# VectorE's program of a four-layer graph network, written out without loops

## The chip, the cores and the metric

The kernel runs on one core of a Trainium2 chip. The metric is the device time of one execution in microseconds (us); of the kernel before it is 8950.29 us, the median of 3 runs (8949.95 to 8952.88). One further execution was recorded by the hardware profiler. All rows below come from that one.

## The reference

A graph has 6250 nodes with 128 features each and 100000 directed edges (`src`, `dst`, sorted by `dst`). Four layers follow each other, each of the form `x = x + layer(relu(layernorm(x)))`:

```python
# layer 0: one weight per edge, then a sum over the edges that leave a node
fsum = sum(tanh(scaled * Wf1 + bf1) @ Wf2 + bf2) * cut          # per edge
agg  = segment_sum(x[dst] * fsum, src);  out = batchnorm(softplus(agg @ Wi1 + bi1) @ Wi2 + bi2)
# layer 1: two graph-attention steps with one head
logit = leaky_relu(a_src[src] + a_dst[dst]);  alpha = softmax of logit over the edges of one dst
out   = layernorm(x + segment_sum(h[src] * alpha, dst) + bias)
# layer 2: a message network on [node, edge_attr_64, global], summed by dst, then a node network
msg   = relu([x[src], edge_attr, g] @ Wm1.T + bm1) @ Wm2.T + bm2
# layer 3: one graph-attention step with eight heads of 16 features
```

## The kernel before, in words

The kernel is written in raw form: each engine (TensorE, VectorE, ScalarE, GpSimd, SyncE) has its own program, and the programs meet only through semaphores. There is no scheduler and no pool of buffers; the order of each engine's instructions is the order in which its program is written. `looped(eng, n, body)` (L87 to L92) runs the first turn ahead of the loop and the rest in it, and `each_half` (L1475) writes the first and the last round of a pass out and loops over those between them.

**Setup** sorts the edges into tiles of 128 edges. VectorE counts the edges of each of 50 groups of source nodes (`count_round`, L609), and then gives every edge its slot. For that the edges lie in seven chunks of 112 columns (`CH`), and for each chunk VectorE makes 25 turns of `slot_round` (L652): two comparisons of the keys with a group number (`equal_to`, L669), four running counts (`running_count`, L673), two copies of the counts' last column (`carry_on`, L678), two products with the mask (`mask`, L681) and two additions into the slots (`gather_slots`, L684). These are twelve engine instructions. Each of the five steps waits for the one before it, on a semaphore whose value goes up by twelve a turn, and the last step has a wait between its two instructions. Then `slot_rows` (L694) turns the chunk's slots into row numbers and raises `chunk_ready`.

Chunk 0 (`helped`) shares its products and additions with GpSimd (L433) and is looped five turns at a time. Chunks 1 to 6 stand in a loop over chunks (L728) around a loop over turns (L729). As soon as a chunk is ready, ScalarE copies its records and row numbers into two small buffers in turn (L561, L563), and GpSimd writes them to the table `edge_records` by indirect DMAs, one for each column (L445). VectorE waits for none of these scatters: while GpSimd scatters chunk c, VectorE already works on chunk c + 1.

**Passes.** Afterwards the edges are worked through in 104 halves of eight tiles, once for each layer step: `layer0_dst_pass` (gathers by `dst`, scatters messages, L1322), `layer0_src_pass` (14 rounds of eight halves, its messages read in order, summed by `src`), `gat_pass` three times (gathers L1467, sums on TensorE L1138, additions on VectorE L1153 and L1154) and `mlp_pass`. Sums of a tile go to the node tile that it belongs to, so VectorE reads eight addresses from a table in SBUF for each half (L1111; L1427 in the source pass), and adds TensorE's sums there. Between the passes dense work on the nodes is already written out without loops.

The change touches VectorE's program only. The programs of the four other engines keep their loops.

## Time and profile before

| | us |
|---|---|
| median of 3 runs | 8950.29 (8949.95 to 8952.88) |
| the profiled execution | 8953.66 |
| its span, first to last instruction | 8951.9 |
| setup to the end of its last scatter | 0 to 1770 |
| `layer0_dst_pass`, `layer0_src_pass` | 1770 to 3110, 3110 to 3349 |
| first and second `gat_pass` | 3458 to 4724, 4796 to 6062 |
| `mlp_pass`, third `gat_pass` | 6156 to 7448, 7609 to 8926 |

The profiled execution took 3.37 us more than the median, and 1.8 us of it lie around its span. What is left between the stages is dense work on the nodes. Over the whole span TensorE's matmuls are busy 37%, VectorE 36%, ScalarE 19% and GpSimd 55%; no engine is full, and each share is a mean over stages that differ. A busy share counts engine instructions alone: register operations, branches and semaphore instructions of a sequencer are not in it. They do show where one line of the kernel is asked for: "DVEq" there is VectorE's sequencer.

### The profile page before, as it was taken

The page shows a single profiled execution, that of the slowest core. Times are in us where ns is not written, and L with a number is a line of the kernel's source. Part 1 is how long each engine was busy: PE and PEld are TensorE (multiplying, and loading weights), DVE is VectorE, ACT ScalarE, POOL GpSimd, SP SyncE. Part 2 cuts the span into 40 slices and gives each one's busy share as a digit, 9 for nine tenths or more (in the row PEclk, how much of TensorE's full clock was granted, in tenths as well). Part 3 has the DMA queues.
Part 4 walks back from the last instruction along what each step waited for, and adds up shares of the span by engine and source line. Part 5 has one row for each costly group of instructions (what it writes and reads, how often), then busy time and mean ns, then how long its engine had stood idle before and what let it go on. Part 6 is the DMA issues. An engine that isn't in the chain of part 4 may idle for free. (4 is left out here: it accounts for less than half of the span.)

```text
span 8951.9 us, 88298 instructions
## 1 busy us (share of the span) xinstructions
PE 3287.6 (37%) x17453; PEld 2892.4 (32%) x17454; DVE 3203.2 (36%) x9795; ACT 1669.7 (19%) x4197; POOL 4932.2 (55%) x5158
## 2 busy tenths in 40 slices
PE   4000000033333394343443343433555656334433
PEld 2000000033333383333332333333555554333333
DVE  8434333322222264222225222225222226433334
ACT  6000000011111183222222222222111113000000
POOL 3444444566656663666663666663666661666664
PEclk9555555566666696656556655556666667555555
DMA  5222222133333372333332333332333331333333
GB/s 201 72 73 74 74 74 74 61 128 124 128 126 124 121 247 82 109 108 110 111 106 86 107 108 114 108 106 75 109 109 111 110 110 34 114 108 108 108 108 93
DMA packets 509663, 951.16 MB, mean 106 GB/s; under 512 B 204459, under 2 KB 240795, under 8 KB 509464
## 3 DMA queue, kind: packets, MB, share of 16 engines
q1 hardware_dynamic: 351448, 646.06, 21.6%
q0 software_dynamic: 158144, 304.31, 12.2%
q8 instruction: 26, 0.43, 0.0%
q14 instruction: 45, 0.37, 0.0%
HBM read 678.22 MB, written 275.17 MB: 107 GB/s over the span
## 5 line engine op out<-in xcount | busy, mean ns | idle before, releaser
L1467 POOL DMA_INDIRECT edge_buf<-node_table,ixr x1664 | 1571.1, 944 | 1054.0 <-issue 463.9
L1467 POOL DMA_INDIRECT Y<-node_table,ixr x1664 | 1569.9, 943 | 957.4 <-issue 515.9
L1154 DVE TENSOR_TENSOR ACC<-ACC,bank 128x129 f32 (+1 forms) x3328 | 973.5, 293 | 2714.1 <-remote 1844.3
L445 POOL DMA_INDIRECT edge_records<-edge_buf x782 | 763.7, 977 | 801.2 <-ACT edge_buf L563 484.1
L1322 POOL DMA_INDIRECT layer_messages<-edge_buf,ixr x832 | 809.0, 972 | 541.5 <-DVE edge_buf L1227 293.4
L1633 PE MATMUL bank<-adc,turned_buf 128*128 x2496 | 323.8, 194 | 1731.1 <-issue 1313.7
L1138 PE MATMUL bank<-Y 128*128 128x129 f32 (+1 forms) x3328 | 750.0, 400 | 519.5 <-issue 374.2
L1138 PE MATMUL bank<-edge_buf,Y 128*128 128x129 f32 (+1 forms) x3328 | 770.3, 410 | 407.2 <-issue 327.1
L1633 PEld LDWEIGHTS bank<-adc,turned_buf 128*128 128x128 bf16 x2496 | 248.9, 104 | 1936.8 <-issue 1885.8
L1138 PEld LDWEIGHTS bank<-Y 128*128 128x128 f32 x3328 | 677.4, 301 | 518.0 <-issue 423.8
L1138 PEld LDWEIGHTS bank<-edge_buf,Y 128*128 128x128 f32 x3328 | 697.2, 310 | 396.0 <-issue 336.2
L1270 PE MATMUL bank<-ident,Y 128*128 128x128 f32 x832 | 204.0, 427 | 942.9 <-DVE Y L1104 867.4
L494 PE MATMUL bank<-Y,H 128*128 128x2 f32 (+1 forms) x6 | 1.4, 358 | 1418.9 <-DVEq L744 1418.9
L1270 PEld LDWEIGHTS bank<-ident,Y 128*128 128x128 f32 x832 | 162.8, 223 | 967.5 <-issue 808.9
L494 PEld LDWEIGHTS bank<-Y,H 128*128 128x128 f32 x6 | 1.4, 325 | 1419.1 <-issue 1419.1
L1227 DVE TENSOR_TENSOR edge_buf<-bank,XI 128x512 f32<-128x512 f32 x208 | 134.0, 686 | 854.5 <-DMA Y<-in_src_dram 583.3
L1282 PE MATMUL bank<-H,Y 128*128 x1664 | 331.1, 383 | 9.6 <-DVEq L1232 9.6
L1282 PEld LDWEIGHTS bank<-H,Y 128*128 128x128 f32 x1664 | 329.1, 302 | 9.8 <-issue 9.8
L1310 ACT COPY Y<-bank 128x512 f32<-128x512 f32 x208 | 123.8, 595 | 1098.6 <-DMA Y<-in_src_dram 766.9
L1711 ACT COPY turned_buf<-bank 64x512 f32<-64x512 f32 x208 | 110.2, 578 | 932.9 <-remote 634.8
L1752 PE MATMUL bank<-wmbT,turned_buf 64*128 64x128 f32 x1664 | 277.7, 331 | 1.1 <-ACT turned_buf L1711 0.7
L561 ACT COPY edge_buf<-ACC 128x70 f32 (+1 forms) x56 | 14.8, 264 | 1384.3 <-DMA edge_records<-edge_buf 707.1
(300 smaller groups left out, 5481.3 us busy)
## 6 DMA issues: line engine op xcount, KB each, us to landing
Y<-onehots SPq DMA_DIRECT2D x416, 512.0 KB
turned_buf<-onehots_turned SPq DMA_DIRECT2D x312, 256.0 KB
edge_buf<-edge_records SPq DMA_DIRECT2D x208, 288.0 KB
layer_messages<-ACC SPq DMA_DIRECT2D x28, 2112.0 KB
onehots<-Y SPq DMA_DIRECT2D x104, 512.0 KB
XI<-layer_messages SPq DMA_DIRECT2D x84, 528.0 KB, 4.5
edge_records<-XI SPq DMA_DIRECT2D x1, 29952.0 KB
onehots_turned<-turned_buf SPq DMA_DIRECT2D x104, 256.0 KB
```

The lines of the kernel that those rows point to most:

```text
L445: pool.indirect_dma_start(rec_d, bass.IndirectOffsetOnAxis(ap=ixs[h][:, j:j + 1], axis=0), rec[h][:, j, :], None, bounds_check=SLOTS - 1, ...
L1138: ins = nc.tensor.matmul(places.at(q, j, w), tiles_of_half(onehots)[:, j, :], messages[:, j, 0:w], start=True, stop=True)
L1154: nc.vector.tensor_tensor(acc, acc, places.at(q, j, w), ALU.add).then_inc(added, 1)
L1227: nc.vector.tensor_tensor(rows[h][:, 4 * n:4 * n + 4, 0:D], bank[2 + n][:, :].rearrange("p (j f) -> p j f", f=D), fields[:, bass.ds(t + 4 ...
L1270: ins = nc.tensor.transpose(bank[j // 4][:, (j % 4) * P:(j % 4) * P + P], tiles_of_half(oh[h])[:, j, :], ident[:, :])
L1282: ins = nc.tensor.matmul(bank[2 + j // 4][:, (j % 4) * P:(j % 4) * P + P], ohT[h][:, j * P:j * P + P], Hflat[:, bass.ds(at[j] * AW, D)], s ...
L1310: nc.scalar.copy(ohT[h][:, at], bank[n][:, :]).then_inc(ohT_ready, 1)
L1322: pool.indirect_dma_start(msg_d, bass.IndirectOffsetOnAxis(ap=ixr[h][:, j:j + 1], axis=0), rows[h][:, j, 0:MW], None, bounds_check=SLOTS_S ...
L1467: pool.indirect_dma_start(ring[q][:, j, 0:w], None, table, bass.IndirectOffsetOnAxis(ap=ixr[q][:, j:j + 1], axis=0)).then_inc(rows_in[q], 16)
L1633: ins = nc.tensor.matmul(picks(q)[:, j * 6 * heads:(j + 1) * 6 * heads], ohbT[q][:, j * P:j * P + P], adc[:, bass.ds(at[j] * (6 * heads), ...
L1711: nc.scalar.copy(attrT[q % 2][:, k * 512:k * 512 + 512], bank[k][0:EA, :]).then_inc(at_ready, 1)
L1752: ins = nc.tensor.matmul(bank[2 + j // 4][:, (j % 4) * P:(j % 4) * P + P], attrT[q % 2][:, j * P:j * P + P], wmbT[:, :], start=True, stop= ...
```

## The change

Five loops of VectorE's program become Python loops, so that each turn has instructions of its own, with constant addresses and constant values in its waits. What is read from memory (the eight addresses of a half) is still read and added up in registers. The order in which VectorE works through its engine instructions is the same.

```diff
+def written_out(n, body):
+    for i in range(n):
+        body(i, i == 0)
...
-                        looped(dve, NB2 // 2, count_round)
+                        written_out(NB2 // 2, count_round)
...
-                        unroll = 5
-                        assert NB2 // 2 % unroll == 0
-                        looped(dve, NB2 // 2 // unroll,
-                               lambda i, first: [slot_round(i * unroll + k, 0, loop_b, (i * unroll + k) * 12, True)
-                                                 for k in range(unroll)])
+                        for i in range(NB2 // 2):
+                            slot_round(i, 0, loop_b, i * 12, True)
...
-                        with dve.Fori(1, CHUNKS) as c:
-                            with dve.Fori(0, NB2 // 2) as i:
+                        for c in range(1, CHUNKS):
+                            for i in range(NB2 // 2):
                                 slot_round(i, c, loop_c, c * (NB2 * 6) + i * 12 - NB2 * 6, False)
...
-                    with dve.Fori(1, ITERS - 1) as i:          # layer0_dst_pass
+                    for i in range(1, ITERS - 1):
                         body(i, False)
...
-                    looped(dve, rounds, body)                  # layer0_src_pass
+                    written_out(rounds, body)
...
-                    each_half(dve, half)                       # gat_pass, and the same in mlp_pass
+                    for n in range(HALVES):
+                        half(n // DEEP, n % DEEP, n)
```

VectorE's program grows from 2630 rows to 13250, waits in brackets counted in. The first place is one turn of `slot_round` in chunks 1 to 6. `Y` and `XI` hold the two masks, `bank` the running counts in PSUM, `H` the counts carried on, and `loop_c` is the semaphore of the steps; `ISA` and `REGISTER_ALU` are register operations. This is VectorE's program before, from the second comparison to the products:

```order
L669 ISA
L669 TENSOR_SCALAR XI<-Y,iota_row 128x224
L663 ISA
L673 ISA [waits loop_c_87]
L673 SCALAR_TENSOR_TENSOR bank<-Y,H,bank 128x112
L673 ISA
L673 SCALAR_TENSOR_TENSOR bank<-Y,H,bank 128x112
L673 ISA
L673 SCALAR_TENSOR_TENSOR bank<-XI,H,bank 128x112
L673 ISA
L673 SCALAR_TENSOR_TENSOR bank<-XI,H,bank 128x112
L663 REGISTER_ALU
```

And this is a whole turn after the change, from the first comparison to the additions:

```order
L675 TENSOR_SCALAR Y<-Y,iota_row 128x224 [waits loop_c_87]
L675 TENSOR_SCALAR XI<-Y,iota_row 128x224
L679 SCALAR_TENSOR_TENSOR bank<-Y,H,bank 128x112 [waits loop_c_87]
L679 SCALAR_TENSOR_TENSOR bank<-Y,H,bank 128x112
L679 SCALAR_TENSOR_TENSOR bank<-XI,H,bank 128x112 x2
L684 TENSOR_SCALAR H<-bank 128x2 [waits loop_c_87]
L684 TENSOR_SCALAR H<-bank 128x2
L687 TENSOR_TENSOR bank<-bank,Y 128x224 [waits loop_c_87]
L687 TENSOR_TENSOR bank<-bank,XI 128x224
L690 TENSOR_TENSOR XI<-XI,bank 128x2x112 [waits loop_c_87] x2
```

The twelve engine instructions stay, in their order; the register operations between them, the branch and the loop's own instructions are gone. Lines have moved by six here and by three further down.

The second place is the turn from one round of `layer0_src_pass` to the next. `ACC` and `H` are the sums of the even and odd tiles, `Y` the one-hot tiles that TensorE multiplies with, `acc_of_s` the table of addresses. Before, the round ends so on VectorE:

```order
L1421 REGISTER_ALU
L1422 ISA [waits added_182]
L1422 TENSOR_TENSOR H<-H,bank 128x128
L91 REGISTER_ALU
L91 COMPARE_AND_BRANCH
```

The next round begins with the loop's index, the load of the addresses and the one-hot tiles:

```order
L91 ISA
L1427 TENSOR_LOAD acc_of_s
L1407 ISA
L1410 TENSOR_TENSOR Y<-bank,XI 128x1024 [waits summed_181,loop_a_85]
L1416 REGISTER_ALU
```

After the change the same turn reads:

```order
L1425 ISA [waits added_182]
L1425 TENSOR_TENSOR ACC<-ACC,bank 128x128
L1425 ISA [waits added_182]
L1425 TENSOR_TENSOR H<-H,bank 128x128
L1430 TENSOR_LOAD acc_of_s
L1413 TENSOR_TENSOR Y<-bank,XI 128x1024 [waits summed_181,loop_a_85]
```

The load and its place stay, and so do the register operations of the additions, whose addresses come from memory; what stood between the last addition and the load is gone.

## Rows read from the trace of the kernel before

**Rows 1.** The profile's page: span, busy time by engine, a DMA queue.

```profile
span 8951.9 us, 88298 instructions
PE 3287.6 (37%) x17453; PEld 2892.4 (32%) x17454; DVE 3203.2 (36%) x9795; ACT 1669.7 (19%) x4197; POOL 4932.2 (55%) x5158
q14 instruction: 45, 0.37, 0.0%
```

**Rows 2.** Busy time by stretch: VectorE third, GpSimd fifth of the five engines.

```profile
204.00:438.00 234.00, 0.00 (x0) 0.00 (x0) 96.97 (x314) 2.94 (x16) 109.07 (x113) 0.50 0.22 70
```

**Rows 3.** One line's instructions, min/median/max ns: the chunks' ends on VectorE.

```profile
L705 DVE TENSOR_SCALAR ACC<-ACC x7: 267/272/275, 201.8 to 1606.7; - x6, 128x112 f32<-128x112 int32 x1
```

**Rows 4.** The same of GpSimd's scatters, 204 to 438 us, with their waits.

```profile
L445 POOL DMA_INDIRECT edge_records<-edge_buf x113: 969/971/1304, 203.5 to 437.7; - x113
...
  ACT edge_buf L563: 81.9, 1
```

**Rows 5.** The turn's closing register operation: 204 to 218, 219 to 357, 360 to 437 us.

```profile
L729 DVEq ALU_OP  x3: 40/40/40, 207.0 to 216.3; - x3
...
L729 DVEq ALU_OP  x6: 5/356/708, 228.6 to 346.5; - x6
...
L729 DVEq ALU_OP  x16: 40/40/40, 362.3 to 431.5; - x16
```

**Rows 6.** Address operations of the running counts: 204 to 218, 219 to 357 us.

```profile
L673 DVEq FUSED_REGOPS  x9: 57/57/700, 208.1 to 217.9; - x9
...
L673 DVEq FUSED_REGOPS  x24: 690/700/1395, 218.7 to 357.0; - x24
```

**Rows 7.** VectorE in order of time, a quick turn: start, us, instruction, [idle before].

```profile
207.56 0.28 DVE L669 TENSOR_SCALAR Y<-Y,iota_row 128x224 bf16 x1 [0.62 <-DVE XI L684]
...
210.78 0.81 DVE L684 TENSOR_TENSOR XI<-XI,bank 128x224 f32 x2
```

**Rows 8.** VectorE in order of time, a slow turn.

```profile
700.73 0.40 DVE L681 TENSOR_TENSOR bank<-bank,Y 128x224 f32<-128x224 f32 x1 [0.50 <-DVE H L678]
701.04 0.39 DVE L681 TENSOR_TENSOR bank<-bank,XI 128x224 f32<-128x224 f32 x1
...
723.99 0.23 DVE L678 TENSOR_SCALAR H<-bank 128x2 f32 x2 [0.98 <-issue]
```

**Rows 9.** One line on VectorE, 1662 to 1712 us, beside the last scatters.

```profile
L202 DVE TENSOR_SCALAR H<-X,mean,var x37: 345/346/551, 1662.1 to 1711.9; 128x128 f32<-128x128 f32 x37
```

**Rows 10.** VectorE in order of time, instructions that wait for each other there.

```profile
1647.38 0.21 DVE L189 TENSOR_TENSOR var<-var 128x52 f32<-128x52 f32 x1 [1.13 <-DVE var L188]
1648.78 0.25 DVE L190 SCALAR_TENSOR_TENSOR var<-var,stats 128x52 f32<-128x52 f32 x1 [1.19 <-DVE var L189]
```

**Rows 11.** Chunk 0's first comparisons: 86 to 107, 107 to 196 us, and waits.

```profile
L669 DVE TENSOR_SCALAR Y<-Y,iota_row x5: 278/348/349, 87.0 to 103.0; 128x224 bf16<-128x224 bf16 x5
...
L669 DVE TENSOR_SCALAR Y<-Y,iota_row x20: 277/278/279, 107.4 to 190.6; 128x224 bf16<-128x224 bf16 x20
...
  POOL XI L433: 2.6, 4
```

**Rows 12.** Source pass, 3204 to 3208 us: the round's close, the load of addresses.

```profile
L91 DVEq ALU_OP  x1: 40/40/40, 3205.5 to 3205.5; - x1
...
L1427 DVEq TENSOR_LOAD <-acc_of_s x1: 1105/1105/1105, 3206.0 to 3206.0; - x1
```

**Rows 13.** Loop operations of VectorE in the destination pass.

```profile
L1251 DVEq FUSED_REGOPS  x50: 62/63/70, 1794.7 to 3045.8; - x50
```

**Rows 14.** What ended GpSimd's idle time between gathers: first, then third gat pass.

```profile
  remote: 165.6, 40
  PE bank L1138: 41.3, 10
...
  remote: 262.2, 100
```

**Rows 15.** Straight code on VectorE between two passes.

```profile
L182 DVE BATCH_NORM_STATS2 stats<-Y x52: 274/276/295, 4738.5 to 4748.4; 128x6 f32<-128x128 f32 x52
```

More of the change, by code:

```diff
@@ L1699, in _ @@
                     meanwhile(nc.vector, Steps(dve, node_steps).then)
-                    each_half(dve, half)
+                    for n in range(HALVES):
+                        half(n // DEEP, n % DEEP, n)
                     add_sums(dve, HALVES - 1, DEEP - 1, one_set, sums[0:1], acc_of_d, w, summed, HALVES, added)
```

## The prediction

> **What bounds the kernel now.** I read the page's busy shares first: no engine is above 55% [rows 1], so the end is set by what the stages wait for, and the change can only pay where VectorE's own sequencer is what the others wait for. The table by stretch shows one stage where that may be: between 204 and 438 us VectorE and GpSimd are each busy less than half and the three others next to nothing [rows 2]. This pattern returns six times: the seven ends of `slot_rows` lie from 201.8 to 1606.7 us, 1404.9 / 6 = 234.15 us apart [rows 3].
>
> One period reads so. GpSimd's scatters of a chunk start at 203.5 us; its next chunk's first one starts at 437.7, after 81.9 us in which it waited for ScalarE's copy of that chunk's numbers [rows 4]. The scatters thus end at 437.7 - 81.9 = 355.8, after 152.3 us, and the copy waits for `chunk_ready`. So the period is the time that VectorE needs for 25 turns and `slot_rows`, and GpSimd's scatters are the shorter of the two.
>
> Those 25 turns are of two kinds [rows 5]. Three end by 216.3 us, six more from 228.6 to 346.5 ((346.5 - 228.6) / 5 = 23.6 us each), sixteen from 362.3 to 431.5 (69.2 / 15 = 4.61 us each). The long turns begin some 13 us after the scatters and go with them. What is slow there is the sequencer: a register operation of the running counts has a median of 57 ns before 218 us, 700 ns after it [rows 6], and the turn's seventeen such operations (counted in the program: fourteen that compute addresses and wait values, a semaphore wait, the index, the branch) come about 1.4 us apart: 17 x 1.4 = 23.8, which is the turn.
>
> **What the change does there.** In a quick turn the first comparison starts at 207.56 and the last addition ends at 210.78 + 0.81 = 211.59 [rows 7], so 4.03 us of the 4.61 are the steps themselves; without loop operations I set 4.1. In a slow turn the seventeen operations go and twelve engine instructions stay. What these cost alone while scatters run is bounded by three rows.
>
> From above: 37 instructions without register operations or waits, beside the last scatters, start (1711.9 - 1662.1) / 36 = 1.38 us apart though each takes 0.35 [rows 9]; twelve of them are 16.6 us. From below: instructions that each wait for the one before come 1.40 us apart there [rows 10], and six of the twelve wait; if the other six ride along, 6 x 1.4 = 8.4 us. In between: inside a slow turn the two products start only 0.31 us apart, and the two copies of the counts fit into 0.23 us [rows 8]. I take these two pairs as one start each and the remaining eight instructions as one each: 10 x 1.38 = 13.8 us, nearest to the row of straight code.
>
> With a slow turn of r us the period is sized from its own parts. The slow stretch lasts from 216.3 to 362.3 - 4.61 = 357.7, 141.4 us, and holds 141.4 / r turns; the other turns take 4.1; and 234.15 - 141.4 - 19 x 4.61 = 5.15 us are `slot_rows` and what follows. For r = 13.8: 10.2 turns in the stretch, 14.8 x 4.1 = 60.5 after and before it, 141.4 + 60.5 + 5.15 = 207.1. That is 27.1 us less, six times: -163. (For r = 16.6: 214.1, -120 in all. For r = 8.4: 180.1, -325.) The loop over chunks and `slot_rows`' own register operations I count at nothing; they are inside the 5.15. What is late next is the scatter itself: with 152 us it ends 50 us ahead of VectorE, so the gain is not cut.
>
> **The other parts.** Chunk 0's five turns outside the loop start (103.0 - 87.0) / 4 = 4.00 us apart, the twenty looped ones (190.6 - 107.4) / 19 = 4.38 [rows 11]; 20 x 0.38 = 7.6, of which a little stays, as four turns there wait for GpSimd, 2.6 us: -7. The count of edges has one long comparison after another, and its register operations lie beside them: 0.
>
> In the source pass a round's end is on the path, because TensorE waits for the next one-hot tiles: from the loop's closing operation at 3205.5 to the load at 3206.0 [rows 12] are 0.5 us, of which I count 0.45 saved, 13 times: -6. The load of 1.1 us stays.
>
> In the destination pass one turn has a closing operation and a branch, and one index operation of 62 ns, 50 times [rows 13]; about 0.1 us a turn lies before what GpSimd's scatter waits for: -5.
>
> In the three gat passes and `mlp_pass` GpSimd sets the pace: gathers in bursts, with 50 gaps of (165.6 + 41.3) / 50 = 4.14 us in the first pass and 100 of 2.62 us in the third [rows 14]. The gaps end with a signal from outside GpSimd, on TensorE's last sums of a burst; VectorE's additions follow it. Its addresses still come from memory, so that part of its program hardly shortens. I count 0 for all four passes, which is the work that hides it. The other way, a loop operation of 0.1 us a round as in the destination pass would be worth 5 us a pass at most. If the cover is gone, that is if the bursts of sixteen split into eights as in the third pass, the first two passes would each have 262 us of gaps for 207 and `mlp_pass` half as much more: 2 x 55 + 27 = +137 us.
>
> **The sum.** -163 - 7 - 6 - 5 = -181. The profiled execution took 8953.7, 3.4 more than the median: 8953.7 - 181 - 3.4 = 8769 us. With r = 16.6 it is 8812, with 8.4 it is 8607.
>
> The Trainium skill's page "SBUF — State Buffer" states, under "Who interferes with whom", that only the port pair shared by VectorE and GpSimd causes contention and that the loser blocks for a whole instruction. By that rule the engine instructions themselves would be what takes long, and they all stay. The trace speaks against it: at an unchanged pace of the scatters, turns take 4.65 us until 216.3 and 23.6 after [rows 5], and what grew are register operations.
>
> **Rivals.**
> *Nothing is won in the slow stretch.* Its cause might hold the engine instructions whatever stands between them, so that a turn still takes 23.6 us. For it: straight code is slowed there too [rows 9]. Against it: 12 x 1.38 is below 23.6. Then only quick turns gain, 19 x (4.61 - 4.1) = 9.7 us a period, -58 in all, and with the other parts -76: 8874. Chance 0.10.
>
> *The slow stretch is cheap*, r about 8.4: the instructions that don't wait ride along as the pairs in rows 8 do. Against it: rows 9. 8607. Chance 0.17.
>
> *The slow stretch vanishes*, because the register operations themselves fill whatever is congested. Then 25 x 4.1 + 5 = 108 us are less than the scatters, and a period is these and a handover, about 154.5: -80 six times, -478 - 18 = -496: 8454. Against it: in rows 9 and 10 nothing but engine instructions and waits run, and they are slow. Chance 0.10.
>
> *Another rhythm of the gathers.* VectorE is quicker after a release, and bursts split: 8769 + 137 = 8906. For it: both rhythms are in this trace. Against it: a release comes from TensorE's sums. Chance 0.06.
>
> *The code arrives late* (slower). The program has 13250 rows for 2630, five times as many, and each is fetched once. If all 45 packets of the instruction queue [rows 1] were VectorE's, there would be 45 x 5.04 = 227. The queue's share shows as 0.0%, so below 0.05% of 16 x 8951.9, or 71.6 us, in all, at most 1.6 us a packet: +363 if each stops VectorE and all lie on the path, 9132. It decides from 181 / 227 = 0.8 us a packet. Against it: 52 straight instructions run from 4738.5 to 4748.4, 0.194 us apart without a gap [rows 15], and code that is fetched in order can be fetched ahead. Chance 0.07.
>
> The Trainium skill's page "Runtime: NRT & Kernel Launch", under "Instruction fetch mechanics", states that blocks of 256 instructions are fetched in sequence while the engine runs, mostly hidden, and that a taken branch out of the fetched window stalls. The straight row agrees as to the first; the loop's branch in rows 12 lies within the 0.5 us there, so no stall of the second kind is seen.
>
> **How the numbers follow.** The forecast, r from 16.6 down to 12, has 0.50. The range takes in the cheap stretch, the rival without gain and the other rhythm: 8590 to 8910, 0.83 in all, and leaves out the vanished stretch and late code. Within 0.2%, 18 us, is what a measurement of this kernel cannot tell from no change. Faster: the forecast, the cheap and the vanished stretch, no gain there, and a third of the other rhythm, 0.89. Same: the rest of that rhythm with little won in setup, and late code that just cancels, 0.05. Slower: late code, 0.06.
>
> **What the profile of the changed kernel would show.** The ends of `slot_rows` 207 us apart (214 or 180 at the bounds); first comparisons beside scatters 14 us apart, about ten turns there; turns of 4.1 us otherwise. The four passes with gathers as long as before, within 5 us each; the source pass 6 us shorter. Wrong would be: slow turns of 23 us, periods of 155, gaps on VectorE at regular distances of some hundred instructions, or a gat pass more than 20 us longer.

## The result, and the profile after

The kernel with VectorE's program written out takes 8714.43 us (median of 8 runs, 8702.17 to 8736.13). The kernel before, run beside it on the same chip, takes 8950.92 (8 runs, 8949.13 to 8954.67). The ratio is 0.9739, with a 95% interval of 0.9728 to 0.9750: faster by 2.6%, or 236 us. The forecast was 181 us less. The profiled execution took 8717.89 us, its span is 8716.2.

The page of the changed kernel, its lines for the span, the engines and the queue that carries instructions (they answer to [rows 1]):

```profile
span 8716.2 us, 79051 instructions
PE 3199.2 (37%) x17453; PEld 2823.5 (32%) x17454; DVE 3185.1 (37%) x9794; ACT 1668.1 (19%) x4197; POOL 4932.2 (57%) x5158
q14 instruction: 141, 1.16, 0.0%
```

The engines have the same work as before: 17453 matmuls, and on VectorE 9794 instructions for 9795, which keep it busy for 3185 us (3203 before). What shrank is the time between its instructions. Three times as much code comes through the instruction queue (1.16 MB for 0.37), and the queue's share still shows as 0.0%.

Where the time went is seen by taking the start of the first indirect DMA of each stage (for the source pass, of its first one-hot tiles) in both traces. A stage is the distance to the start of the next one:

| stage, us | before | after | difference |
|---|---|---|---|
| start to the first scatter | 203.5 | 197.4 | -6.1 |
| scatters of setup, to the destination pass | 1583.9 | 1411.1 | -172.8 |
| `layer0_dst_pass` | 1337.7 | 1329.8 | -7.9 |
| `layer0_src_pass` | 333.5 | 321.6 | -11.9 |
| first `gat_pass` | 1337.9 | 1325.7 | -12.2 |
| second `gat_pass` | 1359.1 | 1352.7 | -6.4 |
| `mlp_pass` | 1454.4 | 1439.7 | -14.7 |
| third `gat_pass`, to the end | 1341.9 | 1338.1 | -3.8 |

That is 179 us in setup, 20 in the two passes of layer 0 and 37 in the four other passes.

**Setup.** The ends of the seven chunks on VectorE after the change (min/median/max ns of the line, first and last start), which answer to [rows 3]:

```profile
L711 DVE TENSOR_SCALAR ACC<-ACC x7: 267/272/273, 195.7 to 1427.9; 128x112 f32<-128x112 int32 x7
```

They are (1427.9 - 195.7) / 6 = 205.4 us apart, 28.8 less than before, and six times 28.8 is the whole difference of the stage. GpSimd's scatters of one chunk, from 404 to 560 us, and the wait that ended them, against [rows 4]:

```profile
L451 POOL DMA_INDIRECT edge_records<-edge_buf x112: 969/971/982, 404.2 to 555.7; - x112
...
  ACT edge_buf L569: 53.7, 1
```

A burst of 112 scatters takes as long as before, (555.7 - 404.2) / 111 = 1.36 us for each. The wait for the next chunk's numbers has fallen from 81.9 to 53.7 us. So VectorE's turns still set the period, and less so.

VectorE in order of time in the same chunk (start, duration, instruction, idle time before it and what ended it): the start of the turn in which the pace falls, a slow turn, and the start of the next:

```profile
426.32 0.28 DVE L675 TENSOR_SCALAR Y<-Y,iota_row 128x224 bf16<-128x224 bf16 x1
...
435.95 0.28 DVE L675 TENSOR_SCALAR Y<-Y,iota_row 128x224 bf16<-128x224 bf16 x1 [1.08 <-DVE XI L690]
...
444.28 0.23 DVE L684 TENSOR_SCALAR H<-bank 128x2 f32<-128x2 f32 x2 [4.13 <-remote]
447.78 0.40 DVE L687 TENSOR_TENSOR bank<-bank,Y 128x224 f32<-128x224 f32 x1 [3.27 <-remote]
448.09 0.39 DVE L687 TENSOR_TENSOR bank<-bank,XI 128x224 f32<-128x224 f32 x1
450.58 0.39 DVE L690 TENSOR_TENSOR XI<-XI,bank 128x224 f32<-128x224 f32 x1 [2.10 <-remote]
451.98 0.39 DVE L690 TENSOR_TENSOR XI<-XI,bank 128x224 f32<-128x224 f32 x1 [1.01 <-DVE XI L690]
452.76 0.43 DVE L675 TENSOR_SCALAR Y<-Y,iota_row 128x224 bf16<-128x224 bf16 x1 [0.39 <-DVE XI L690]
```

The slow turns are still there without a single register operation in them: 452.76 - 435.95 = 16.8 us for the twelve instructions. The pair of products still starts 0.31 us apart, as in [rows 8], but its cost isn't gone: 2.5 us pass before the next instruction starts. The chunk's turns start, one after the other, 3.9 us apart six times, then 9.6, 16.8, 16.2, 18.2, 16.1, 17.5, 15.4, 16.8, 12.1, then 3.9 again to the end. The other chunks have nine slowed turns each as well.

VectorE is not alone in this. GpSimd's own sequencer runs a register operation ahead of each scatter. It takes 29 ns in the first 22 us of the chunk and about 700 later:

```profile
L451 POOLq MOVE  x27: 29/29/29, 404.0 to 425.1; - x27
...
L451 POOLq MOVE  x69: 5/699/1398, 446.9 to 555.7; - x69
```

SyncE's loop operations (L383) take 0.69 us and more there, where their median is 59 ns or less in the kernel with a pause in every half below. ScalarE's register operations, at most five in a row, stay at 35 to 64 ns. The engine instructions themselves are no slower: the first comparison has a median of 0.28 us in either stretch.

**Source pass.** VectorE at the end of a round, and the load of the addresses there (against [rows 12]):

```profile
3000.20 0.28 DVE L1425 TENSOR_TENSOR H<-H,bank 128x128 f32 x1
3001.43 1.23 DVE L1413 TENSOR_TENSOR Y<-bank,XI 128x1024 f32<-128x1024 f32 x1 [0.95 <-PE bank L1452]
...
L1430 DVEq TENSOR_LOAD <-acc_of_s x1: 1103/1103/1103, 3000.2 to 3000.2; - x1
...
L1413 DVE TENSOR_TENSOR Y<-bank,XI x14: 1225/1225/1225, 2938.4 to 3137.5; 128x1024 f32<-128x1024 f32 x14
```

The load now begins with the round's last addition; before it came about half a microsecond later. A round takes (3137.5 - 2938.4) / 13 = 15.32 us.

**Destination pass.** What ended GpSimd's idle time before its scatters there, after the change:

```profile
  DVE edge_buf L1230: 279.5, 53
  issue: 254.2, 779
```

It waits for VectorE's messages 53 times, 5.3 us each.

**Gathers.** GpSimd's waits between the gathers of the first `gat_pass` and of `mlp_pass` (against [rows 14]):

```profile
L1470 POOL DMA_INDIRECT Y<-node_table,ixr x416: 938/944/956, 3280.2 to 4495.6; - x139
...
  issue: 247.5, 781
  remote: 143.2, 36
  PE bank L1141: 61.1, 15
```

The pass still gathers in bursts of sixteen, with 51 gaps of (143.2 + 61.1) / 51 = 4.01 us where there were 50 of 4.14. Its last gather starts 1235.6 us after the first (4495.6 - 3260.0); before, the two starts were 1241.5 apart. That is 6 us of the pass's 12; the other 6 lie after the last gather.

### The profile page after: what moved, and what is told of

Its sections match the earlier page's. It is cut to its first block and busy times, and to the rows that moved or that the text cites. A ratio compares the mean times of both kernels' runs of the same rounds, so it can differ in the third digit from the quotient of the medians.

```text
span 8716.2 us, 79051 instructions
## 1 busy us (share of the span) xinstructions
PE 3199.2 (37%) x17453; PEld 2823.5 (32%) x17454; DVE 3185.1 (37%) x9794; ACT 1668.1 (19%) x4197; POOL 4932.2 (57%) x5158
## 3 DMA queue, kind: packets, MB, share of 16 engines
q0 software_dynamic: 158144, 304.31, 12.6%
q14 instruction: 141, 1.16, 0.0%
## 5 line engine op out<-in xcount | busy, mean ns | idle before, releaser
L1325 POOL DMA_INDIRECT layer_messages<-edge_buf,ixr x832 | 808.7, 972 | 533.7 <-DVE edge_buf L1230 279.5
L1141 PE MATMUL bank<-edge_buf,Y 128*128 128x129 f32 (+1 forms) x3328 | 734.6, 392 | 465.3 <-issue 369.0
L1637 PE MATMUL bank<-adc,turned_buf 128*128 x2496 | 279.0, 192 | 1647.0 <-issue 1308.2
L1637 PEld LDWEIGHTS bank<-adc,turned_buf 128*128 128x128 bf16 x2496 | 225.2, 106 | 1852.7 <-issue 1810.3
L1141 PEld LDWEIGHTS bank<-edge_buf,Y 128*128 128x128 f32 x3328 | 660.5, 294 | 448.5 <-issue 366.4
L1285 PE MATMUL bank<-H,Y 128*128 x1664 | 328.8, 381 | 12.2 <-DVEq L1235 11.5
L1285 PEld LDWEIGHTS bank<-H,Y 128*128 128x128 f32 x1664 | 325.7, 299 | 14.8 <-issue 14.7
L1616 ACT ACTIVATE bank<-z,zero 128x64 f32<-128x64 f32 x104 | 33.0, 318 | 1223.4 <-issue 1170.9
```

Of the source, the lines that this page charges most:

```text
L1141: ins = nc.tensor.matmul(places.at(q, j, w), tiles_of_half(onehots)[:, j, :], messages[:, j, 0:w], start=True, stop=True)
L1285: ins = nc.tensor.matmul(bank[2 + j // 4][:, (j % 4) * P:(j % 4) * P + P], ohT[h][:, j * P:j * P + P], Hflat[:, bass.ds(at[j] * AW, D)], s ...
L1325: pool.indirect_dma_start(msg_d, bass.IndirectOffsetOnAxis(ap=ixr[h][:, j:j + 1], axis=0), rows[h][:, j, 0:MW], None, bounds_check=SLOTS_S ...
L1637: ins = nc.tensor.matmul(picks(q)[:, j * 6 * heads:(j + 1) * 6 * heads], ohbT[q][:, j * P:j * P + P], adc[:, bass.ds(at[j] * (6 * heads), ...
```

## Which part of the change pays

The runs below were made on several chips, and the kernel before took 8865.0, 8932.4 or 8867.4 us there; each ratio goes by the kernel before on the same chip. The theory was the prediction's: each instruction of VectorE's sequencer costs more than a microsecond while GpSimd scatters, so most of the gain comes from fewer of them there. The rival was that the gain comes from the passes, or from the written-out code as such, wherever it stands.

**Chunks alone.** The kernel before, with only the two loops of chunks 1 to 6 written out.

```diff
-                        with dve.Fori(1, CHUNKS) as c:
-                            with dve.Fori(0, NB2 // 2) as i:
+                        for c in range(1, CHUNKS):
+                            for i in range(NB2 // 2):
```

> Only the loops over chunks 1 to 6 and their turns are written out; chunk 0, the count and all passes keep their loops. In the profile of the changed kernel the six periods of setup are 205.4 us for 234.15. If these are a gain of their own: 6 x 28.8 = 173 us, 8778 us. If part of the setup's gain came from the other edits (code that lies elsewhere, another rhythm), it is less than 150 us: over 8800.

Measured: 8691.47 us, 0.9802 [0.9786, 0.9818]. The chunks' ends:

```profile
L705 DVE TENSOR_SCALAR ACC<-ACC x7: 266/270/273, 201.9 to 1422.9; 128x112 f32<-128x112 int32 x7
```

The period is (1422.9 - 201.9) / 6 = 203.5 us, for 232.7 in the next run, which keeps these loops and ran on the same chip. Two lines of the change thus give 173 us.

**Passes alone.** The kernel before, with the passes written out and setup looped as it was.

```diff
-                    with dve.Fori(1, ITERS - 1) as i:          # layer0_dst_pass
+                    for i in range(1, ITERS - 1):
...
-                    looped(dve, rounds, body)                  # layer0_src_pass
+                    written_out(rounds, body)
...
-                    each_half(dve, half)                       # gat_pass and mlp_pass
+                    for n in range(HALVES):
+                        half(n // DEEP, n % DEEP, n)
```

> Everything is written out but setup, whose three loops stay. The prediction counted 11 us for the source and the destination pass and nothing for the four passes with gathers: 8940 us. By the trace of the changed kernel the stages after setup are 57 us shorter together: 8894 us if that comes from the written-out code of these passes, and near 8940 if it is another rhythm of the bursts that setup's end happens to bring.

Measured: 8791.11 us, 0.9914 [0.9898, 0.9931]; so the passes give 74 us here, more than the 57 that the two traces above show. Chunk ends, then GpSimd's gathers of the first `gat_pass`, and then the same gathers in the kernel with the chunks alone, whose passes are looped:

```profile
L711 DVE TENSOR_SCALAR ACC<-ACC x7: 267/273/275, 201.5 to 1597.4; - x6, 128x112 f32<-128x112 int32 x1
...
L1473 POOL DMA_INDIRECT edge_buf<-node_table,ixr x416: 942/947/1189, 3408.3 to 4601.0; - x139
L1473 POOL DMA_INDIRECT Y<-node_table,ixr x416: 942/947/957, 3428.6 to 4624.3; - x139
...
  issue: 240.1, 782
  remote: 190.2, 50
```

```profile
L1467 POOL DMA_INDIRECT edge_buf<-node_table,ixr x416: 938/944/1189, 3257.4 to 4462.4; - x139
L1467 POOL DMA_INDIRECT Y<-node_table,ixr x416: 938/944/953, 3277.6 to 4485.9; - x139
...
  issue: 250.9, 782
  remote: 189.9, 49
  PE bank L1138: 3.9, 1
```

The two profiles are of one chip, so their passes can be set side by side. From stage start to stage start the written-out passes are shorter by 16.7 (destination), 7.3 (source), 18.4, 19.5 (first and second `gat_pass`), 13.2 (`mlp_pass`) and 3.4 us (third), 78.5 in all. Of the first `gat_pass`'s 18.4, the stretch from first to last gather gives 12.5 (1216.0 for 1228.5). Its gaps between bursts are 3.6 us less (190.2 for 193.8), and the time that GpSimd spends between gathers without any wait on record, "issue", is 10.8 less; each gather is 3 ns longer. The rest, 6 us, lies after the last gather.

The two parts multiply to 0.9802 x 0.9914 = 0.9718, near the 0.9739 of the whole change: they don't hinder each other. The prediction's reason holds for the larger part. The rival holds for the smaller.

## What a slow turn is made of

**Six more instructions a turn.** The changed kernel with three more copies of a count in each half of `carry_on`, which are written over; the numbers stay as they are. If each instruction has a price of its own, the slow turn grows by six prices; if a turn is held as a whole, or by its six waits, it doesn't.

```diff
+                                for k in range(0 if helped else 3):
+                                    v.tensor_scalar(cums[h][:, :, k:k + 1], cum[:, :, CH - 1:CH], 0.0, None, ALU.add).then_inc(count, 1)
...
-                            step(8, carry_on)
-                            step(10, mask)
-                            step(12, gather_slots)
+                            more = 0 if helped else 6
+                            step(8 + more, carry_on)
+                            step(10 + more, mask)
+                            step(12 + more, gather_slots)
```

> The changed kernel with six more instructions in each turn of chunks 1 to 6: three copies of the two counts' last columns into unused columns, each as small as the copy that is there (0.08 us apart when nothing holds them up), and no further wait. In the changed kernel a turn beside scatters takes 16.8 us with twelve engine instructions and one wait of the sequencer, 1.29 us each. Theory A, each instruction has that price there: such a turn takes 16.8 + 6 x 1.29 = 24.5 us, a quick one 4.5, and a period grows from 205 to about 225 us. Theory B, each of the turn's six waits has a price of 2.8 us and what follows one rides along: such a turn stays near 17.5 us, and a period is about 213 us, for the quick turns alone.

Measured: one run of 8846.69 us. Its chunk ends, and three starts of a turn: the one in which the pace falls, and two slow ones:

```profile
L714 DVE TENSOR_SCALAR ACC<-ACC x7: 269/272/273, 196.5 to 1555.5; 128x112 f32<-128x112 int32 x7
...
440.87 0.28 DVE L675 TENSOR_SCALAR Y<-Y,iota_row 128x224 bf16<-128x224 bf16 x1
...
450.36 0.28 DVE L675 TENSOR_SCALAR Y<-Y,iota_row 128x224 bf16<-128x224 bf16 x1 [0.39 <-DVE XI L692]
...
474.30 0.28 DVE L675 TENSOR_SCALAR Y<-Y,iota_row 128x224 bf16<-128x224 bf16 x1 [1.15 <-DVE XI L692]
```

The turns of this chunk that are slow from end to end take 23.9, 24.5, 25.9, 25.2 and 24.5 us, 24.8 in the mean, for 16.7 over the seven such turns of the chunk shown above: 8.1 / 6 = 1.35 us for each added instruction. In a quick turn all six together cost 0.4 us (4.3 for 3.9). So in the written-out turn the price is per instruction, and 12 x 1.35 = 16.2 is all but the whole turn. The looped turn doesn't follow that rule: its 29 instructions would be 39 us at this price and took 23.6. There the seventeen register operations come 1.4 us apart and the engine instructions start between them (register operations at 236.32 and 237.72 us, a running count at 237.07). Taking the seventeen out therefore saved 6.9 us a turn, and not 1.4 for each. The period goes to (1555.5 - 196.5) / 6 = 226.5 us: six small instructions lose 21 of the 29 us that the change won.

**No loads beside the scatters.** The changed kernel with SyncE's loads of edge attributes after the first two left out, and the padding written after the scatters. The edge attributes in the table are therefore not the right ones. A rival had it that SyncE's DMAs beside the scatters make the stretch slow.

```diff
-                                pad_messages(i * part, part)
...
+                                elif not first:
+                                    sp.sem_inc(attr_in[h], 16)
...
+                        for k in range(1, scatter_rounds):
+                            pad_messages(k * part, part)
```

> The changed kernel without SyncE's DMAs beside the scatters: the loads of edge attributes are left out after the first two (the records then carry those attributes), and the padding of the message table is written after the last scatter. In the changed kernel and in the paced ones VectorE's slow stretch begins within 1 us of SyncE's first load beside the scatters (425.2 us in the second chunk) and lasts until GpSimd pauses. Theory C, that DMA sets it off: without it the turns take 3.9 us throughout and a period is that of the scatters, 150 to 158 us. Theory A, GpSimd's full queue of instructions does: it is full either way, and turns stay at 16.8 us.

Measured: one run of 8831.97 us. The chunk ends:

```profile
L713 DVE TENSOR_SCALAR ACC<-ACC x7: 269/272/273, 195.6 to 1423.1; 128x112 f32<-128x112 int32 x7
```

The period is 204.6 us for 205.4, and the slow turns take 16 to 18 us as before. This rival falls. The kernel as a whole is slower since the padding now stands after the scatters instead of beside them.

## Scatters with pauses

If the scatters that GpSimd issues one after the other are the cause, spacing them out must bring VectorE back to pace. Where they wait for earlier ones to land, two things change at once: fewer are under way, and GpSimd pauses. The next runs separate them as far as they do.

**Groups of three and four.** The changed kernel; ahead of each group of 4, 4, 3 and 3 scatters GpSimd waits until the group before the last has landed, by two semaphores for each half (ScalarE and SyncE then wait for both). The second kernel is the one before with the same edit.

```diff
+                                if j == 8:
+                                    pool.wait_ge(scattered[h], i * (16 * 7) + 16 * 4)
+                                if j == 11:
+                                    pool.wait_ge(scattered_b[h], i * (16 * 7) + 16 * 4)
+                                if j in (0, 4) and (h or later(i)):
+                                    other = (scattered_b if j else scattered)[1 - h]
+                                    pool.wait_ge(other, i * (16 * 7) + (16 * 7 if h else 0))
...
-                                    .then_inc(scattered[h], 16)
+                                    .then_inc((scattered_b if j in (4, 5, 6, 7, 11, 12, 13) else scattered)[h], 16)
```

> The changed kernel, and GpSimd's scatters of setup go out in groups of three or four: ahead of each group its sequencer waits until the last group but one has landed, so that at most eight are under way and its queue of instructions does not fill. The pace of the scatters themselves, 1.28 us each, should hold. Theory A, VectorE's sequencer is held up while GpSimd's queue of instructions is full: turns take 3.9 us throughout, and the period becomes that of the scatters, 155 us for 205: six times 50, 8415 us. Theory B, the traffic of the scatters holds it up: turns beside scatters stay at 16.8 us and the time at 8714 us, give or take 20.

> The kernel before with all its loops, and the same pacing of the scatters in setup. Theory A: turns take 4.6 us throughout, the period is that of the scatters, 155 us for 234: six times 79, 8477 us, and what writing out wins in the chunks (173 us) is then nothing, since VectorE's 25 turns are shorter than the scatters either way. Theory B: turns beside scatters stay at 23.6 us, 8950 us.

Measured: 8443.9 us, 0.9529 [0.9513, 0.9545], and for the kernel before with the edit 8710.6, 0.9829 [0.9812, 0.9845]. Chunk ends of the first, and two of its scatters in order of time; then the chunk ends of the second:

```profile
L730 DVE TENSOR_SCALAR ACC<-ACC x7: 269/272/273, 195.8 to 1242.8; 128x112 f32<-128x112 int32 x7
...
610.05 0.97 POOL L465 DMA_INDIRECT edge_records<-edge_buf  x1 [0.43 <-issue]
617.05 0.97 POOL L465 DMA_INDIRECT edge_records<-edge_buf  x1 [6.03 <-issue]
```

```profile
L724 DVE TENSOR_SCALAR ACC<-ACC x7: 267/267/275, 202.0 to 1442.4; - x6, 128x112 f32<-128x112 int32 x1
```

The periods are 174.5 and 206.7 us, 31 and 27 less than without the edit. But slow turns remain, in the first kernel three or four of 14 to 17 us a chunk and more of 6 to 13, although the waits let at most eight scatters be under way. The slow stretch shown ends when GpSimd happens to stand still: it idles for 6 us before 617.05, and the turns that start at 616.42 on VectorE take 3.9 us again, where the one before took 16.8. So the number of scatters under way isn't what matters by itself. The theory of a full queue had both periods at 155 us, and neither is.

**A pause in every half.** One wait and a signal more in the changed kernel: after each fourteen scatters GpSimd waits until they have landed. The second kernel is the one before with the same lines; the third has the pause after each 28.

```diff
+                            pool.wait_ge(scattered[h], i * (16 * SC) + 16 * columns)
+                            pool.sem_inc(tick, 1)
```

```diff
+                            if h:
+                                pool.wait_ge(scattered[h], i * (16 * SC) + 16 * columns)
+                                pool.sem_inc(tick, 1)
```

> The changed kernel, and GpSimd waits after each 14 scatters until they have landed, about 2.5 us; within the 14 nothing is paced and its queue of instructions fills as before. Theory D, VectorE gets some 75 to 90 instructions through after the scatters start, and only then one per 1.3 us, until GpSimd pauses: 14 scatters take 18 us, 60 instructions of VectorE, so no turn is slow; a period is eight times 14 x 1.276 + 3, 167 us for 205, and the time 0.974 - 6 x 38 / 8951 = 0.948 of the kernel before. Theory A, the full queue: it is full for the last third of each 14, so a third of the turns beside scatters is slow (about 4 in place of 8), and a period is 175 to 185 us, as with the paced scatters, ratio 0.953 or more.

> The kernel before with the same pause after each 14 scatters. Its loops send 29 instructions a turn. Theory D: 88 of them take 14 us, so the last 4 us of each 18 are slow; 25 turns still end before the scatters do, and a period is 167 to 172 us for 234: 6 x 64 = 385 us, ratio 0.957, and writing out the chunks is worth next to nothing beside it. Theory A: slow for a third of the time, periods of about 195 to 205 us as with the paced scatters, ratio near 0.98.

> The changed kernel with the pause after every second 14 only. Theory D: in each 28 scatters (36 us) VectorE is quick for 23 us and slow for 13, then the pause gives it the quick stretch back: 6.6 turns a time, four times a chunk, so that 25 turns end with the scatters; a period is about 4 x 28 x 1.276 + 4 x 3 = 155 to 162 us, ratio 0.945. If a pause gives back less than the start of a burst does, turns stay slow for longer and a period is over 170 us.

Measured: 8363.28 us, 0.9431 [0.9416, 0.9447], the fastest kernel of this study; 8459.0, 0.9538 [0.9522, 0.9554] for the kernel before with the pause; 8464.51, 0.9541 [0.9525, 0.9557] for the pause after 28. The first kernel's chunk ends, its scatters over the whole span, and a stretch of both engines in order of time:

```profile
L713 DVE TENSOR_SCALAR ACC<-ACC x7: 266/269/470, 195.7 to 811.0; 128x112 f32<-128x112 int32 x7
...
L451 POOL DMA_INDIRECT edge_records<-edge_buf x782: 971/974/3982, 197.5 to 1334.6; - x196
...
238.18 0.97 POOL L451 DMA_INDIRECT edge_records<-edge_buf  x1 [2.85 <-issue]
239.46 0.97 POOL L451 DMA_INDIRECT edge_records<-edge_buf  x1 [0.30 <-issue]
...
258.05 0.97 POOL L451 DMA_INDIRECT edge_records<-edge_buf  x1 [2.28 <-issue]
...
239.88 0.28 DVE L677 TENSOR_SCALAR Y<-Y,iota_row 128x224 bf16<-128x224 bf16 x1
...
243.92 0.39 DVE L677 TENSOR_SCALAR Y<-Y,iota_row 128x224 bf16<-128x224 bf16 x1
```

A pause of 2.3 to 2.9 us after each fourteen scatters, and no slow turn is left: all 25 turns of a chunk take 3.9 to 4.5 us, while scatters start 1.28 us apart between the pauses. The chunks end (811.0 - 195.7) / 6 = 102.6 us apart, half the time. VectorE now runs far ahead, and GpSimd sets the stage, with 782 scatters from 197.5 to 1334.6 us, 162 us a chunk for the 167 expected. The kernel before with the pause:

```profile
L707 DVE TENSOR_SCALAR ACC<-ACC x7: 267/272/273, 202.0 to 997.1; - x6, 128x112 f32<-128x112 int32 x1
...
L445 POOL DMA_INDIRECT edge_records<-edge_buf x782: 971/974/3985, 203.8 to 1340.0; - x196
```

Its chunks are 132.5 us apart, and its scatters take as long, 1136.2 us for 1137.1. So once GpSimd pauses, writing the chunks out is worth nothing: the looped turns, 4.6 us but for single ones of up to 7.7, are already shorter than the scatters. What still sets the two kernels apart, 1.1%, lies elsewhere: 6 us ahead of the scatters, and 76 us in the passes (21.8, 9.3, 16.4, 18.8, 5.4 and 3.9 in their order).

With the pause after 28 the chunks end 178.5 us apart:

```profile
L714 DVE TENSOR_SCALAR ACC<-ACC x7: 266/270/272, 195.6 to 1266.4; 128x112 f32<-128x112 int32 x7
```

The turns are quick for the first 25 to 28 us. Three or four of 7 to 12 us follow, then four of 13 to 18, and only after the third pause, which lasts 5.6 to 6.9 us, five or six quick ones: a pause of 2.8 us gives back only a part of the pace, for a short while. I had expected it to give back a full quick stretch, and a period of 155 to 162.

## Pauses in the gathers

Since passes gather and scatter by the same kind of instruction, GpSimd's gathers were spaced in the same way: ahead of each group of four it waits until the group before the last has landed. VectorE waits for each half's rows on two semaphores in place of one. The first kernel has this alone, the second this and the scatters in groups of three and four.

```diff
+                if j % 4 == 0 and not (first and q == 0):
+                    pool.wait_ge((rows_b if j else rows_in)[before], full)
...
-                    ...).then_inc(rows_in[q], 16)
+                    ...).then_inc((rows_in if j < 4 else rows_b)[q], 16)
```

> The changed kernel with GpSimd's gathers in the three gat passes and in mlp_pass sent out in groups of four: ahead of each group its sequencer waits until the last group but one has landed, so that its queue does not fill. Theory A, a queue full of gathers also holds up what the other engines signal: the gap behind a burst, 4.9 us from start to start in the first two gat passes, shrinks by 1 to 3 us, 50 times a pass, and the kernel gains 150 to 500 us over all four. Theory B, the gaps are TensorE's sums: they stay, and the waits cost up to 0.1 us a group, 0 to 60 us slower in all.

> The changed kernel with both: scatters of setup and gathers of the four passes paced. The pacing of the scatters alone was worth 0.9529 / 0.9739, 2.2% of the changed kernel. If the two are independent, the ratio to the kernel before is 0.953 plus what the pacing of the gathers alone adds or takes.

Measured: 8741.65 us, 0.9784 [0.9768, 0.9801], and 8577.94, 0.9602 [0.9586, 0.9618]. The first is 0.45% slower than the change alone (0.9739), the second is behind the scatters in groups alone (0.9529). Beside the kernel with six more instructions, whose passes are the changed kernel's and which ran on the same chip, the paced gathers make the first `gat_pass` 2.5 us longer, the second 1.3 shorter, `mlp_pass` 12.6 and the third `gat_pass` 11.6 longer. Two kernels with the same passes on this chip, the one with six more instructions and the one without loads, differ by up to 7.5 us in a pass (1323.7 and 1331.2 in the first, 1443.6 and 1450.5 in `mlp_pass`), so only the longer third pass is clear of that. Spacing the gathers wins nothing, then, and costs a little; how much of that is VectorE's second wait is not shown.

## Why the prediction was right, and where it wasn't

**The mechanism in setup** was right: register operations of VectorE's sequencer at more than a microsecond each beside the scatters set the period, and without them it falls. 163 us were forecast and 172.8 came.

**The slow turn was mis-sized.** Forecast were 13.8 us, measured are 16.7. The step that failed is the counting of the two pairs (the products, the copies of the counts) as one start each because their instructions start together in [rows 8]. They start together, but each still costs its place: the run with six more instructions gives 1.35 us for every added one. The upper bound, 16.6 from the straight code of [rows 9], was the right value, and by it the same working gives 120 us and not 163; that 163 came so near to 172.8 is luck in part. Three other terms offset the slow turn: by the chunk listed above, the turns that aren't quick are nine in 138.7 us, where 10.2 in 141.4 were forecast; the sixteen others take 3.91 us (4.1 forecast), 62.6 in all for 60.5; and `slot_rows` with what follows takes 4.1 for 5.15. So 138.7 + 62.6 + 4.1 = 205.4, against 207.1. The start of the stretch isn't tied to the scatters as I took it: it begins 22 us after the first scatter of the chunk (426.3 for 404.2) where before it began 13 us after. Its end is: the last slowed turn ends at 565, nine us after the last scatter's start, and before at 362.6, eight us after. The prediction's own end, 357.7, was read too early. The closing operation at 362.3 is that of a slowed turn of 14.1 us, not of a quick one, so the chunk before has seven slowed turns in 145.9 us and eighteen quick ones.

**Chunk 0** gave 6.1 us for 7. **The source pass** gave 11.9 for 6: the turn of a round is shorter by 0.58 us (from the last addition to the next one-hot tiles 1.81 us before, 1.24 now), and a round by 0.8 (209.4 / 13 = 16.11 before, 15.32 now). I had counted 0.45, the loop's closing operations alone. **The destination pass** gave 7.9 for 5. GpSimd's waits for VectorE's messages there fell from 293.4 us (63 times) to 279.5, and its time without a wait on record rose from 248.1 to 254.2: the wait is shorter, and part of it is given back.

**The four gather passes** are the step that failed outright: 0 forecast, 37 us measured, and 55 beside each other on one chip (18.4 + 19.5 + 13.2 + 3.4). My reason, that TensorE's last sums end a gap and VectorE's additions only follow, holds for the gaps: in the first pass these lose 2.6 us (206.9 to 204.3), 3.6 beside each other on one chip, as the "other way" of the prediction had it. It left two things out that I didn't look for. One is the time between gathers inside a burst, put down to nothing that the profile shows: 250.9 us before, 247.5 after, 240.1 in the run with the passes alone. The other is the end of a pass, from its last gather to the next stage's first: in the first `gat_pass` 96.4 us before, 90.1 after. There VectorE's additions do not follow at no cost. Its additions in that pass and the register operation ahead of each, before and then after:

```profile
L1154 DVEq FUSED_REGOPS  x832: 5/46/737, 3504.1 to 4723.5; - x167
L1154 DVE TENSOR_TENSOR ACC<-ACC,bank x832: 291/291/293, 3504.2 to 4723.6; 128x129 f32 x167
```

```profile
L1157 DVEq FUSED_REGOPS  x832: 46/46/46, 3305.3 to 4512.8; - x167
L1157 DVE TENSOR_TENSOR ACC<-ACC,bank x832: 290/291/293, 3305.4 to 4512.9; 128x129 f32 x167
```

The last addition starts 23.4 us after the last gather before (4723.6 for 4700.2) and 17.3 after (4512.9 for 4495.6): these are the 6 us. It goes so in the first two passes of every kernel here. Where the last addition starts 16 to 17 us after the last gather, the end takes 90 to 91 us in the first pass and 111 in the second; where it starts 22 to 23 us after, 95 to 97 and 115 to 118. VectorE also had more to run than I took it to have: from the first gather to the last, 2145 register operations before and 808 after, since the waits between the additions need none now. And the slow pace comes up beside these bursts of gathers too: 196 of the 2145 took over 0.4 us, and none of the 808. That this is why VectorE lagged is likely and not shown, since in the second pass of the changed kernel it lags as well (23.3 us) with no operation slow. In `mlp_pass` the end fell from 189.3 to 180.7 us, but that can't be put down to the change: other kernels have 179 to 182 with loops there and up to 189 without. Of the 55 us that the whole forecast fell short by, these passes are 37; 10 are the chunks, 6 the source pass, 3 the destination pass, and chunk 0 takes 1 back.

**The rivals.** *Nothing is won in the slow stretch*: a turn there went from 23.6 to 16.7 us, so no. *The slow stretch is cheap*: no, in the written-out turn each instruction pays. *It vanishes*: not by this change, since code without register operations falls into it too; it vanishes when GpSimd pauses. *Another rhythm of the gathers*: 51 gaps for 50 in the first pass, no split into eights. *The code arrives late*: 141 packets of instructions for 45, and the quick turns of straight code are 3.9 us apart with no hole at any distance.

The Trainium skill's page "SBUF — State Buffer" ("Who interferes with whom") has VectorE and GpSimd block each other on a shared port pair, for a whole instruction at a time. The pause in every half speaks against it as the cause here: the same instructions of both engines run beside each other, a turn in 3.9 us and a scatter each 1.28 us. And SyncE's sequencer, which is neither of the two, is slowed in the same stretch. The Trainium skill's page "Runtime: NRT & Kernel Launch" ("Instruction fetch mechanics") has sequential code fetched ahead, mostly hidden. The trace agrees: the straight turns show no stall.

## What to carry to other kernels

An engine's loop operations cost little until something makes its sequencer slow (here 0.7 us a quick turn, 6.9 a slow one). In code without them every engine instruction then has its price, also those that start together with another. Before a loop is written out, look for what makes the sequencer slow: here one wait in GpSimd's program gave 4.6% to the kernel as it was, the written-out loops 2.6%, and both together 5.7%. And where a stage is set by a chain of engines, look at its end and at the time put down to no wait as well as at the gaps: that is where most of the gain in the first gather pass lay, which I counted at nothing.

## What the runs showed of the hardware

While GpSimd issues indirect DMAs without a pause, VectorE's sequencer falls from full pace, in written-out code to one instruction in 1.3 to 1.4 us: a turn of twelve takes 16.7 us, one of eighteen 24.8. In looped code it falls to one register operation in 1.4 us, with engine instructions between them: 29 in 23.6 us. GpSimd's and SyncE's own sequencers fall with it (29 to 700 ns for a register operation of GpSimd's), and the same pace shows on VectorE beside the gathers of the first two `gat_pass`es while its loops are there.

It doesn't fall at once. By the records of the traces, 69 to 84 instructions of VectorE pass first in 21 to 26 us with the chunks written out, 85 to 96 in 18 to 23 with six more a turn, and 87 to 109 in 14 to 18 with them looped, register operations counted. Neither a fixed number nor a fixed time comes out of this. A pause of GpSimd of 2.3 to 2.9 us after each fourteen scatters keeps the stretch from beginning; after each 28 it doesn't. Rests of 5.6 to 6.9 us in the kernels with waits ended one. In the changed kernel GpSimd's engine also idles for 5.6 us before 310.3, yet the turns beside and behind that take 16.8 and 15.4 us; so an idle engine alone is not enough.

What fills up is open. It isn't SyncE's loads beside the scatters (205.4 us a chunk with them, 204.6 without), not the profiler's recording (the profiled execution took 3.4 us more than the median of the others), and not the number of scatters under way alone, since groups of three and four still let it happen. Two more things are open. In the first two `gat_pass`es most traces show an extra distance of 2.8 us between two gathers inside a burst, where 1.25 is usual, five to eight times a pass, before and after the change. On the two chips where the change's passes gained most, the kernels with written-out passes have one to three of them, those with looped passes eight. Seven fewer are 7 x (2.8 - 1.25) = 10.9 us, which is the 10.8 of "issue" above; what makes them come and go is not known. And why VectorE ends a pass 16 to 17 us behind the last gather in some kernels with written-out passes and 22 to 23 in others, no run here shows.
